# The tail of a two-layer transformer kernel: retention by tokens, tree weights split earlier, a shorter decision step

### Which function is being tuned?

```python
# end of the second cross-attention: x is 1024 tokens x 256
x = x * rsqrt(mean(x * x, -1) + 1e-6) * norm_w
x = x @ proj_w.T + proj_b
# retention and convolution, x is (B=8, T=128, D=256)
a = sigmoid(decay_logit)
s_t = a * s_(t-1) + (1 - a) * x_t                   # a scan over the tokens
y = einsum('tbd,ed->tbe', S, W) + b                 # retention
y = y + (conv1d(x, conv_w, 5 taps, padding 2) + conv_b)
# trees: 8 trees of 255 nodes, depth 7
logits = x @ W_in.T + b_in                          # 2040 wide
decisions = logits > 0
acts = silu(logits)
# follow each tree's decisions from the root to a leaf;
# dmap is one on the nodes of that path and zero elsewhere
out = (acts * dmap) @ W_out.T
```

### What was edited?

- The projection after the cross-attention goes by pairs of tiles, and the squares are made and summed while the attention still runs (pairs 0 to 2) or during the projection (pair 3).
- ACT makes the scan's inputs and the middle tap of the convolution. DVE scans in two halves and adds four side taps. PE makes the retention product with the tokens on the partitions, and adds the convolution to it in the same PSUM bank with products by the identity matrix.
- The input weight of the trees is loaded, rounded (ACT) and split (DVE) in four quarters during the second cross-attention; the output weight is rounded by ACT behind the convolution's middle tap, and split by DVE within the first tree tile. POOL splits no weights any more.
- The tokens for the trees are rounded (ACT) and split (DVE) by pairs as they are transposed, not by tiles in the loop.
- In the tree loop only the inner nodes are decided, the path's roots are set once, the bias is added and the nodes are masked in two halves, and the loop is written out.

```diff
 # PE
-            pe.wait_ge(s["o_drained"], B * C)
             pe.wait_ge(s_projw, 1)
-            project_tokens(w[:, 5], ringD, AT)
-            pe.wait_ge(s_sq, 1)
-            for t in range(TILES):
...
+            pe.wait_ge(s["kv_drained"], 3 * B)
+            for pair in range(TILES // 2):
+                if ringD.banks[ringD.fills % len(ringD.banks)] == 6:
+                    pe.wait_ge(s["o_scaled"], UNITS)
+                if pair == 3:
+                    sum_squares(3, 1)
+                project_tokens(w[:, 5], ringD, AT, tiles=range(2 * pair, 2 * pair + 2))
...
-                project_features(h, W["l1a"][:, 0], ringD, KT)
...
+                        pe.matmul(ps[:, banks[pair], t * D:(t + 1) * D], AT[:, c, (2 * pair + t) * P:(2 * pair + t + 1) * P],
+                                  W["l1a"][:, 0, c, :], start=(t == 0 and c == 0), stop=False, skip_group_check=True)
+            pe.wait_ge(s_conv, 2)
...
+                        i = pe.matmul(ps[:, banks[pair], t * D + c * P:t * D + (c + 1) * P],
+                                      QT[:, c, (2 * pair + t) * P:(2 * pair + t + 1) * P], ident, start=False, stop=True, skip_group_check=True)
...
+            transpose_last(0)
+            transpose_last(1)
+            pe.wait_ge(s_tree_lo, 4)
             tree_logits(0)
+            transpose_last(2)
+            transpose_last(3)
 # ACT, in the second cross-attention and behind it
+                    if j in ROUND_AT:
+                        round_tree_weights(ROUND_AT[j])
+                    if j in SQUARE_AT:
+                        square(SQUARE_AT[j])
...
+            for c in range(C):
+                i = act.activation(QT[:, c, :], XT[:, c, :], ACT.Identity, scale=v("conv_w")[:, c * TAPS + TAPS // 2:c * TAPS + TAPS // 2 + 1],
+                                   bias=dk[:, c:c + 1])
...
+                i = act.activation(wo_hi[:, cols], wout[:, cols], ACT.Copy)
 # DVE
+                    if j in REST_AT:
+                        split_tree_weights(REST_AT[j])
...
-                    i = dve.tensor_tensor(AT[:, o, h * BANK:(h + 1) * BANK], ps[:, bank, :], QT[:, o, h * BANK:(h + 1) * BANK], ALU.add)
...
+            for pair in zip(side_taps(dve, 0), side_taps(dve, 1)):
+                link(pair[1])
...
-                if not (isinstance(i, int) and i == TILES - 1):
-                    split_tile(i + 1)
-                link(dve.tensor_scalar(dec, logit, 0.0, None, ALU.is_gt))
-                link(dve.tensor_scalar(tree3(path)[:, :, 0:1], tree3(logit)[:, :, 0:1], 0.0, 1.0, ALU.mult, ALU.add))
+                link(dve.tensor_scalar(tree3(dec)[:, :, 0:inner], tree3(logit)[:, :, 0:inner], 0.0, None, ALU.is_gt))
...
-                dve.tensor_tensor(nodes, nodes, path, ALU.mult).then_inc(s_path, 1)
+                for part in range(2):
+                    cols = slice(part * 8 * P, min((part + 1) * 8 * P, WIDTH))
+                    dve.tensor_tensor(nodes[:, cols], nodes[:, cols], path[:, cols], ALU.mult).then_inc(s_path, 1)
+                if i == 0:
+                    dve.wait_ge(s_tree_hi, 5)
+                    for n in range(4):
+                        cols = slice(n * NB * D // 4, (n + 1) * NB * D // 4)
+                        dve.tensor_tensor(wo_lo[:, cols], wout[:, cols], wo_hi[:, cols].bitcast(F32), ALU.subtract).then_inc(s_tree_lo, 1)
 # POOL
-            for r, (raw, hi, lo) in enumerate(((win, wi_hi, wi_lo), (wout, wo_hi, wo_lo))):
-                w = raw.shape[1] // CH
-                for n in range(CH):
-                    cols = slice(n * w, (n + 1) * w)
-                    pool.tensor_tensor(hi[:, cols], raw[:, cols], k("ones").broadcast_to([P, w]), ALU.mult).then_inc(s_tree_hi, 1)
...
-                    pool.tensor_tensor(lo[:, cols], raw[:, cols], hi[:, cols].bitcast(F32), ALU.subtract).then_inc(s_tree_lo, 1)
```

More of the change, by code:

```diff
@@ L77, in rotations @@
     return [(mat, h, o) for h in range(2) for mat in ("k", "q") for o in range(C)]
[L80 to L93, removed]
+ROUND_AT = {24: 0, 28: 1, 32: 2, 36: 3}
+REST_AT = {26: 0, 30: 1, 34: 2, 38: 3}
+SQUARE_AT = {56: 0, 58: 1, 60: 2}
+QUARTER = WIDTH // 4
 def staggered(stages):
@@ L338, in build @@
         s_dk = sem("decays_ready")
[L339 removed]
+        s_dx = sem("retention_inputs_ready")
+        s_conv = sem("convolution_ready")
         s_projw = sem("scaled_projection_ready")
[L341 removed]
+        s_xlast = sem("last_tokens_split")
         s_logit = sem("logits_filled")
@@ L352, in build @@
         WSLOT = {"l0x": (0, 16), "l0a": (1, 16), "l0f": (0, 32), "l1x": (1, 32), "l1a": (0, 48)}
-        win = big_a[:, 0:C * WIDTH]
-        wout = big_a[:, 4096:4096 + NB * D]
+        wout = big_a[:, 0:NB * D]
         slab = slab_a
         mt_hi = at("mt_hi", 0, [P, NB, P], F32R)
-        mt_lo = at("mt_lo", 8, [P, NB, P], F32R)
-        mt = at("mt", 16, [P, NB, P])
[L360 to L368, removed]
+        mt_lo = at("mt_lo", 16, [P, NB, P], F32R)
+        wo_hi = at("wo_hi", 24, [P, NB * D], F32R)
+        x_hi = at("x_hi", 40, [P, C, N], F32R)
+        x_lo = at("x_lo", 48, [P, C, N], F32R)
+        bin_b = at("bin_b", 56, [P, WIDTH])
+        wi_hi, wi_lo = [], []
+        for slab, kb in ((slab_a, 12), (slab_a, 64), (slab_ctxs, 0), (slab_w, 24)):
+            wi_hi.append(at(f"wi_hi{len(wi_hi)}", kb, [P, C, QUARTER], F32R))
+        for slab, kb in ((slab_w, 28), (slab_weights, 4), (slab_weights, 8), (slab_weights, 12)):
+            wi_lo.append(at(f"wi_lo{len(wi_lo)}", kb, [P, C, QUARTER], F32R))
+        slab = slab_norm
+        w_raw = at("w_raw", 0, [P, 4, C, QUARTER])
+        slab = slab_w
+        wo_lo = at("wo_lo", 0, [P, NB * D], F32R)
+        mt = at("mt", 16, [P, NB, P])
         kv_hi = at("kv_hi", 0, [P, 3, C, D], F32R)
@@ L394, in build @@
         dk = sb("dk", [P, 8])
+        da = big_b[:, 0:C * N].rearrange("p (c n) -> p c n", c=C)
+        dx = big_b[:, C * N:2 * C * N].rearrange("p (c n) -> p c n", c=C)
+        banks_last = []
         PAIRS_B = (NBLK + 1) // 2
@@ L408, in left, with side_taps @@
             return not isinstance(i, int) or i * 2 * UB + u < NBLK * UB
-        def convolution(eng, c):
+        def side_taps(eng, c):
             xt = XT[:, c, :].rearrange("p (b s) -> p b s", s=S)
             y = QT[:, c, :].rearrange("p (b s) -> p b s", s=S)
[L414 to L422, removed]
+            for sh in (-2, -1, 1, 2):
+                w = v("conv_w")[:, c * TAPS + TAPS // 2 + sh:c * TAPS + TAPS // 2 + sh + 1]
+                lo, hi = max(0, -sh), S - max(0, sh)
+                yield eng.scalar_tensor_tensor(out=y[:, :, lo:hi], in0=xt[:, :, lo + sh:hi + sh], scalar=w,
+                                               in1=y[:, :, lo:hi], op0=ALU.mult, op1=ALU.add)
         block = ctx.enter_context(nc.Block())
@@ L517, in _ @@
                 load_biases(blk_n, e)
-            for b in range(B):
+            for b in range(CT):
+                load_split(b)
+            sp.wait_ge(st["l1x"]["qk_ready"], 8)
+            sp.dma_start(w_raw[:].rearrange("p q c n -> p (q c n)"), a["w_in"]).then_inc(s_tree_w, 16)
+            for b in range(CT, B):
                 load_split(b)
             sp.wait_ge(st["l1x"]["kv_filled"], B * 3)
-            sp.dma_start(win, a["w_in"]).then_inc(s_tree_w, 16)
             sp.dma_start(wout, a["w_out"]).then_inc(s_tree_w, 16)
@@ L677, in cross, with sum_squares @@
                         values(u)
+            def sum_squares(pair, bank):
+                pe.wait_ge(s_sq, pair + 1)
+                for t in (2 * pair, 2 * pair + 1):
+                    for c in range(C):
+                        i = pe.matmul(ps[:, bank, t:t + 1], XT[:, c, t * P:(t + 1) * P], k("ones"), start=(c == 0), stop=(c == C - 1))
+                if pair >= 2:
+                    i.then_inc(s_squares, 1)
             def cross_difference(s, project_kv):
@@ L713, in cross_difference @@
                         values(j // 2 - 2)
+                    if j == 2 * UNITS:
+                        sum_squares(0, 0)
+                    if j == 2 * UNITS + 1:
+                        sum_squares(1, 0)
+                        sum_squares(2, 0)
             def self_attention(s, wo, q_ready, start):
@@ L966, in _ @@
-            transpose_tokens(0)
-            transpose_tokens(1)
-            pe.wait_ge(s_tree_lo, CH)
+            pe.wait_ge(s_dd, ringD.fills)
+            banks = []
+            for pair in range(TILES // 2):
+                banks.append(ringD.to_fill(pe))
+                pe.wait_ge(s_ret, pair // 2 + 1)
+                for t in range(2):
+                    for c in range(C):
+                        pe.matmul(ps[:, banks[pair], t * D:(t + 1) * D], AT[:, c, (2 * pair + t) * P:(2 * pair + t + 1) * P],
+                                  W["l1a"][:, 0, c, :], start=(t == 0 and c == 0), stop=False, skip_group_check=True)
@@ new lines, in _, with transpose_last @@
+            pe.wait_ge(s_conv, 2)
+            for pair in range(TILES // 2):
```

(187 more changed lines are left out.)

95 lines of the change are left out of this document (29 added, 66 removed).

### What does the profiler show before the change?

How to read it: one execution, slowest core, us unless ns; L and a number is a source line. 1 busy time by engine, 2 the same in 40 slices (tenths; PEclk the granted TensorE clock), 3 DMA queues, 4 the chain that set the end, 5 groups by cost and what they waited for, 6 DMA issues and landing times.

```text
span 1057.9 us, 20230 instructions
## 1 busy us (share of the span) xinstructions
PE 844.0 (80%) x7352; PEld 693.8 (66%) x7352; DVE 788.6 (75%) x1774; ACT 577.1 (55%) x1451; POOL 189.8 (18%) x234
## 2 busy tenths in 40 slices
PE   2799998967886359999995379999999724588896
PEld 2488886555564249999994137777777611477775
DVE  5278887697594638888884766888888589599995
ACT  1588884554543137677752247888888500224423
POOL 6000001031040510000035001111111191024324
PEclk9899999979987569999999578999999956689999
DMA  9122320211300146656634000111110500000001
GB/s 368 55 91 92 114 79 1 81 41 63 158 2 11 55 149 239 235 208 211 252 110 122 13 1 1 41 41 41 42 42 21 199 0 0 0 1 0 0 0 41
DMA packets 33073, 85.19 MB, mean 81 GB/s; under 512 B 5720, under 2 KB 15456, under 8 KB 28256
## 3 DMA queue, kind: packets, MB, share of 16 engines
q1 hardware_dynamic: 27376, 75.99, 19.9%
q0 software_dynamic: 1536, 4.20, 1.2%
q10 hardware_dynamic: 4080, 3.93, 1.1%
HBM read 62.61 MB, written 19.40 MB: 78 GB/s over the span
## 4 chain that ended last, share of the span: by engine, by line
PE 58%; DVE 23%; ACT 8%; issue 5%; POOL 3%; DMA 2%; SPq 0%; DVEq 0%; ACTq 0%; POOLq 0%
PE ps L582 22%; PE ps L907 8%; PE ps L614 7%; PE ps L620 4%; PE ps L561 4%; ACT e L1166 3%; PE ps L628 3%; DVE XN L1403 2%; DVE mx L1527 2%; PE ps L571 2%; POOL moe_in L1984 2%; PE ps L760 1%; ACT kts L1105 1%; PE ps L546 1%; DVE big_b L1924 1%
## 5 line engine op out<-in xcount | busy, mean ns | idle before, releaser
L1166 ACT ACTIVATE e<-ps,mx 128x256 f32<-128x256 f32 x256 | 119.0, 476 | 38.8 <-DVE mx L1527 38.6
L614 PE MATMUL ps<-kts,QM 32*128 32x256 f32 x768 | 94.5, 417 | 10.8 <-ACT e L1166 4.5
L1527 DVE TENSOR_REDUCE mx<-ps 128x4 f32<-128x1024 f32 x64 | 78.3, 1224 | 28.8 <-PE ps L614 28.0
L614 PEld LDWEIGHTS ps<-kts,QM 32*128 32x128 f32 x768 | 57.3, 192 | 31.7 <-issue 18.0
L582 PE MATMUL ps<-ctx_hi,kv_hi 128*128 128x256 f32 x192 | 60.9, 317 | 20.8 <-POOL ctx_lo L1950 17.4
L1789 DVE TENSOR_TENSOR w_lo<-big_a,w_hi 128x1024 fp32r<-128x1024 f32 x60 | 73.0, 1223 | 3.8 <-ACT w_hi L1276 3.7
L1276 ACT ACTIVATE w_hi<-big_a 128x1024 fp32r<-128x1024 f32 x60 | 63.2, 1060 | 16.3 <-PE ps L907 16.0
L582 PE MATMUL ps<-xb_hi,w_hi 128*128 128x256 f32 x240 | 69.0, 288 | 3.0 <-DVE xb_lo L1772 1.6
L1307 ACT ACTIVATE gact<-ps,bb1s 128x256 f32<-128x256 f32 x120 | 50.5, 472 | 38.4 <-PE ps L582 21.7
L2024 POOL TENSOR_TENSOR mt_lo<-mt,mt_hi 128x512 fp32r<-128x512 f32 x32 | 44.5, 1422 | 132.4 <-ACT mt L1371 132.4
L582 PE MATMUL ps<-xb_lo,w_hi 128*128 128x256 f32 x240 | 67.6, 281 | 0.0
(11 more groups left out here) (237 smaller groups left out, 2643.9 us busy)
## 6 DMA issues: line engine op xcount, KB each, us to landing
big_a<-in_we SPq DMA_DIRECT2D x30, 1024.0 KB, 6.6
ctxs<-in_ctxT SPq DMA_DIRECT2D x16, 256.0 KB, 2.9
ctx_parts<-ctx_hi SPq DMA_DIRECT2D x16, 256.0 KB, 2.0
ctx_parts<-ctx_lo SPq DMA_DIRECT2D x16, 256.0 KB, 2.7
ctx_hi<-ctx_parts SPq DMA_DIRECT2D x16, 256.0 KB, 2.7
ctx_lo<-ctx_parts SPq DMA_DIRECT2D x16, 256.0 KB, 3.3
moe_in<-big_b SPq DMA_DIRECT2D x1, 3840.0 KB, 18.1
xs<-moe_in SPq DMA_DIRECT2D x15, 256.0 KB, 5.2
```

The lines of the kernel that those rows point to most:

```text
L614: return pe.matmul(ps[:, bank, half * SK:(half + 1) * SK], QM[32 * r:32 * r + 32, mp, g, b * 2 * S:(b + 1) * 2 * S], kts[32 * r:32 * r + 3 ...
L1166: i = act.activation((e1, e2)[mp][:, u % 4, r * SK:(r + 1) * SK], ps[:, r, mp * SK:(mp + 1) * SK], ACT.Exp, bias=mx[:, u % 4, n:n + 1], ac ...
L1527: dve.tensor_reduce(mx[:, u % 4, 4 * hp:4 * hp + 4], ps[:, 2 * hp:2 * hp + 2, :].rearrange("p r (m n) -> p (r m) n", m=2), X_AXIS, ALU.max ...
```

### How fast was the old version?

| what | before |
|---|---|
| time, median of 3 executions | 1062.09 us (1058.33 to 1063.11) |
| time of the profiled execution | 1059.75 us |
| its span | 1057.9 us |
| PE busy | 844.0 us (80%) |
| DVE busy | 788.6 us (75%) |
| ACT busy | 577.1 us (55%) |
| POOL busy | 189.8 us (18%) |
| mean granted clock of TensorE | 0.898 of full speed |

### What did the forecast say?

The prediction took the serial last 222 us as the place of gain, with POOL slowing normalisation and PE bounding the tree loop after DVE's relief. 1062 - 29 - 8 + 3, rounded up a little, gave 1027 us, range 1012 to 1043.

### What happened to the run time?

The kernel now needs 3.2% less time.

The changed kernel takes 1025.09 us (median of 4 executions, 1024.97 to 1025.90), the kernel before 1060.21 us (median of 4, 1055.72 to 1063.11) on the same chip. The ratio is 0.9677, 95% interval 0.9654 to 0.9700: about 35 us less.

What follows compares the result with a forecast made beforehand.

Steps and rivals of the forecast that it cites:

- slow end: Whole kernel: inserted operations stall the attention in full (about 11 us), normalisation no quicker, loop at 16 us: about 1068 us; slower 0.03.
- The main cause: Normalisation before the trees: POOL's weight rounding and splitting slows DVE's sixteen writes, 22.0 us against 5.8; 16 us back.
- Squares within the attention and projection by pairs: Stretch after the second cross-attention: squares made inside the attention and a projection in pairs give about 6 us.
- 3 us that the attention would grow: Second cross-attention, PE 97% busy: four roundings, four splits of about 1.1 us each and some squares add 3 us.
- The retention without the sum behind the convolution, and with ACT's share: Retention and convolution: dropping the sum, and ScalarE's share of retention's inputs and of the convolution, give some 7 us.
- The tree loop: Eight tree tiles: period falls from 16.1 us to 15.0 us a tile, and seven periods give 8 us.
- PE alone would bound the loop: Tree loop: token splits and half the decisions leave DVE, about 5 us; PE then bounds it at 15.0 us a tile.
- The first tile's output-weight split hides behind PE: First tile of the tree loop: splitting the output weight there was claimed to hide behind PE; no size given.
- The rival, that normalisation would not be quicker because POOL wasn't what slowed it: Normalisation before the trees: no quicker without POOL's work; part of the slower case, about 1068 us, chance 0.03.

### Why was the prediction right, and where its terms were off?

The forecast was 1027 us, 1012 to 1043, and faster with a chance of 0.94. The time is 1025.09 us. The forecast's terms add up to 1028 us, not 1027; and its slow end, 1068 us, isn't the sum of its terms, which give 1060 (1062, less the 6 and 7 us that it leaves standing, plus 11). That the sum came so near is partly luck, for two errors cancel: up to the first tree product the kernel gained 32.0 us where 26 were forecast, and behind it 4.1 us where 8 were forecast. These sizes, and those below, compare two traces from a row of the attention ahead of the change's first work, at which they are 1.3 us apart.

The main cause was named: POOL had rounded and split the tree weights for 32.4 us just while DVE normalised, and held up DVE's normalising writes. Sixteen of them took 22.0 us, and take 5.9 us in the changed kernel. With POOL's work taken out of this stretch of the kernel before, ACT rounding later and the rests left out, the time fell from 1060.52 to 1043.04 us, 17.5 us of the 35, and in the trace 16.1 us had been won when the last normalising write ended. With 34.6 us of foreign work on POOL put back into the changed kernel it rose by 15.9 us to 1041.01. The forecast had 16 us for it, from the difference between a slow and an undisturbed pair.

Squares within the attention and projection by pairs were forecast at 6 us, less 3 us that the attention would grow. The balance of 3 us was right, but both sizes were too small. From the attention's last product to the last normalising write the kernel before took 41.9 us, with POOL quiet 25.7, and the changed kernel 16.2: pairs and squares gave 9.5 us. The attention grew by 6.5 us. Of this, 1.1 us are the four splits on DVE: behind each of them, and nowhere else up to the last two units, the row maxima move back by 0.28 us. The roundings and squares on ACT moved none of them. The other 5.4 us came in the last two units. There PE sums squares (1.05 and 1.84 us), and there the granted clock of TensorE falls: it was 0.83 of full speed from 825 to 830 us and 0.50 (1.2 GHz) from 830 to 835, after 5 us in which PE was busy for 4.67, while in the kernel before it stayed at 1.00 (2.4 GHz). Eight products with the keys in the changed kernel, and eight in the kernel before:

```profile
830.30 2.08 PE L613 MATMUL ps<-kts,QM 32*128 32x256 f32 x8
...
826.98 1.13 PE L614 MATMUL ps<-kts,QM 32*128 32x256 f32 x8
```

By the last row maximum, ahead of PE's first sum of squares, 1.8 of the 5.4 us had come already, so the squares on PE aren't the whole of it. How the rest divides between them and the clock was not tried, nor why the clock fell.

The retention without the sum behind the convolution, and with ACT's share, was forecast at 7 us and gave 8.0: 4.0 from the last normalising write to the end of the scans, 4.0 from there to the first add. The last normalisation with the split by pairs gave another 4.9 us to the first tree product, which the forecast didn't have. With POOL quiet, the kernel before takes as long for these three stretches as ever, so they aren't POOL's. Otherwise these sizes come from comparing the traces' events; no run undid them singly.

The tree loop was forecast to pass to PE at 15.0 us a tile and to give 8 us in seven periods. From the first tree product to the end of the span it gave 4.1 us (143.3 to 139.3). The seven periods alone, between the first bias add and the eighth, did give 7.6 us, but by another sum: six of them gave 11.5 us, and the first took 3.9 us more (15.9 against 12.0). The remaining losses, 3.1 and 0.5 us, lie ahead of the first bias add and behind the last. The step that failed is that PE alone would bound the loop. DVE stayed at 19.1 of 20 us, because the four POOL operations of each tile now meet its smallest operations: one on 16 columns that takes 0.18 us alone took 1.22 us. The token splits that had met POOL before were gone, and the holding moved on to the operations behind them. The period became 14.74 us. With POOL's operations narrowed it was 14.56 us, bounded by PE with ACT's drains, so in the steady state the forecast's limit was nearly the right one (its rows, 950.77 to 965.54 us, give 14.8). The loss was at the loop's first and last tiles, where narrowing POOL's work won most of its 8.1 us.

"The first tile's output-weight split hides behind PE" was wrong: it adds to DVE's chain. With that split narrowed the kernel took 1020.80 us, 4.3 us less. The first bias add also came late: it stands behind the last two token splits in DVE's order, and 11.0 us after the first tree product, where it was 8.0 us before. Those 3.1 us were read, not tried.

The rival, that normalisation would not be quicker because POOL wasn't what slowed it, fell with both runs that moved POOL's work: the writes took 5.9 us without it and 22.7 us with it, whatever the order of the stages.

### What carries over to other kernels?

Before work goes to an idle engine, look at what runs beside it: 32 us of POOL work off the critical path cost this kernel 16 to 17.5 us on it, seen in the mean of one DVE line (1.42 us against 0.41) while its neighbours kept theirs. When operations that absorbed such a hold are removed, price the ones that will stand in their place, since in these rows the hold goes by POOL's operations and not by the size of DVE's. What is taken out of a serial tail and put into a stage that PE fills is in part paid there: here the tail lost 9.5 us and the attention grew by 6.5. And two traces are compared from an event ahead of the change: executions of the same kernel were up to 2.2 us apart there, and the balance in question was 3 us.

### What did the runs show of the hardware that was not expected?

Beside POOL's `tensor_tensor` operations, each DVE operation of the kinds that are held took about as long as one POOL operation, however small it was: in one tree tile of the changed kernel four DVE operations, three of them of 8 to 16 columns, took 5.38 us beside four POOL operations of 5.49 us in all. A DVE add that reads PSUM (0.86 us a pair) and the batch-norm statistics (0.75 us) weren't slowed beside the same kind of POOL work. The Trainium skill (SBUF — State Buffer, section "Who interferes with whom") says that a DVE instruction with two SBUF inputs contends with a GpSimd instruction that reads SBUF; the first-level operations, with both inputs in SBUF, agree: 1.16 to 1.22 us beside POOL, 0.17 us in the run in which POOL's operations were narrow.
